# Clearing the rows behind each expert's end during attention, and unit loads in another order

**Profile.** One profiled execution on the slowest core, in us unless ns is written; L12 is line 12 of the kernel. 1 busy time (PEld: TensorE's weight loads), 2 busy tenths in 40 slices (PEclk: granted clock), 3 DMA queues, 4 the chain that ended last, 5 costly groups with the idle time before them and its releaser, 6 DMA issues.

```text
span 977.4 us, 20728 instructions
## 1 busy us (share of the span) xinstructions
PE 872.1 (89%) x7444; PEld 363.6 (37%) x7444; DVE 809.9 (83%) x1150; ACT 742.0 (76%) x1427; POOL 389.0 (40%) x750
## 2 busy tenths in 40 slices
PE   4679999999999999999999999999998748999960
PEld 2431332222333322233232223323223636888840
DVE  5799899999999899989989999998971735777746
ACT  2544899999889889988988998898886535777730
POOL 4441113462326134431713443261352164666670
PEclk9776999999999999999999999999998779999985
DMA  4352012101100201210110130011011366777726
GB/s 120 101 173 72 23 29 69 44 22 62 47 23 18 85 20 39 91 46 17 44 62 18 46 111 19 22 62 36 2 33 67 127 204 197 243 231 233 242 65 258
DMA packets 48309, 83.58 MB, mean 86 GB/s; under 512 B 11605, under 2 KB 22672, under 8 KB 48209
## 3 DMA queue, kind: packets, MB, share of 16 engines
q1 hardware_dynamic: 43216, 73.80, 24.1%
q0 software_dynamic: 4992, 8.48, 2.6%
HBM read 54.19 MB, written 29.48 MB: 86 GB/s over the span
## 4 chain that ended last, share of the span: by engine, by line
PE 56%; ACT 17%; DVE 15%; issue 5%; DMA 3%; POOL 2%; SPq 1%; DVEq 0%; POOLq 0%; ACTq 0%
PE psum L1583 18%; PE psum L1569 17%; ACT probs L929 16%; DVE nmax L1101 9%; PE psum L1725 7%; PE psum L1737 5%; PE psum L1602 2%; DMA w1u<-w_dram 2%; PE psum L1558 1%; POOL y_dram L795 1%; PE psum L1714 1%; PE psum L1747 1%; ACT pv_sb L865 1%; DVE stats L1024 1%; DMA x_sb<-in_L_attn_x 1%
## 5 line engine op out<-in xcount | busy, mean ns | idle before, releaser
L1101 DVE TENSOR_REDUCE nmax<-psum 128x1 f32<-128x1024 f32 x512 | 596.8, 1215 | 42.5 <-PE psum L1558 41.6
L929 ACT ACTIVATE probs<-psum 128x512 f32<-128x512 f32 x1024 | 559.4, 594 | 62.5 <-PE psum L1569 55.3
L1558 PE MATMUL psum<-k_stack,q_stack 48*128 48x512 bf16 x1024 | 334.1, 390 | 8.4 <-DVE nmax L1101 4.1
L1569 PE MATMUL psum<-q_stack,k_stack 51*128 51x512 bf16 x1024 | 332.0, 385 | 10.1 <-ACT probs L929 4.1
L1583 PE MATMUL psum<-probs,v_stage 128*32 128x256 f32 x4096 | 327.8, 392 | 0.7
L607 POOL CAST nmax_p<-nmax 128x8 bf16<-128x8 f32 x64 | 12.3, 192 | 390.2 <-DVE nmax L1101 390.2
L1569 PEld LDWEIGHTS psum<-q_stack,k_stack 51*128 51x128 bf16 x1024 | 72.1, 93 | 230.7 <-ACT probs L929 175.5
L1583 PEld LDWEIGHTS psum<-probs,v_stage 128*32 128x32 f32 x4096 | 81.3, 108 | 193.7 <-ACT probs L929 152.6
L795 POOL DMA_INDIRECT y_dram<-y_rows,unit_to x92 | 98.7, 1073 | 55.6 <-DVE y_rows L1397 33.5
L1379 DVE TENSOR_TENSOR hid_hl<-hid,hid_hl 128x512 fp32r<-128x512 f32 x92 | 63.6, 692 | 50.3 <-ACT hid_hl L950 48.8
L1725 PE MATMUL psum<-xuT,w1u 128*128 128x512 f32 x276 | 76.0, 429 | 19.5 <-DMA w1u<-w_dram 17.9
(11 more groups left out here) (206 smaller groups left out, 719.4 us busy)
## 6 DMA issues: line engine op xcount, KB each, us to landing
w1u<-w_dram SPq DMA_DIRECT2D x23, 514.0 KB, 4.6
w2u<-w_dram SPq DMA_DIRECT2D x23, 512.5 KB, 5.0
xu<-rows_dram SPq DMA_DIRECT2D x23, 260.0 KB, 2.8
w_dram<-w_parts SPq DMA_DIRECT2D x8, 514.0 KB
w_dram<-w_parts SPq DMA_DIRECT2D x8, 512.5 KB
w_raw<-in_L_ffn_W SPq DMA_DIRECT2D x16, 256.0 KB, 3.2
y_in<-y_dram SPq DMA_DIRECT2D x8, 512.0 KB, 6.6
q_dram<-q_parts SPq DMA_DIRECT2D x8, 384.0 KB, 2.9
```

The source lines that it names most:

```text
L929: nc.scalar.activation(probs[:, kt % RING, half * 512:(half + 1) * 512], score_bank("score", n, j), ACT.Exp, scale=SCALE).then_inc(score_r ...
L1101: nc.vector.tensor_reduce(nmax[:, m % SLOTS, qt:qt + 1], both, AX.X, ALU.max, negate=True).then_inc(max_read, 1)
L1558: ins = mm(max_bank("max", m, qt, half=half), q_stack[rows_of(s, 0, ROWS), place(s), qt * P:(qt + 1) * P], k_stack[rows_of(s, 0, ROWS), pl ...
L1569: mm(score_bank("score", n, 2 * kt + half), k_stack[rows_of(s, 0, KROWS), place(s), kt * P:(kt + 1) * P], q_stack[rows_of(s, 0, KROWS), pl ...
```

**Old kernel.**

| What | Before |
|---|---|
| time, median of 3 runs | 978.02 us (977.14 to 978.62) |
| the profiled execution | 979.23 us, its span 977.4 us |
| TensorE busy | 872.1 us (89%) |
| VectorE busy | 809.9 us (83%) |
| ScalarE busy | 742.0 us (76%) |
| GpSimd busy | 389.0 us (40%) |
| SyncE's wait for `ends_at` (line 512) | 16.4 us, once |
| TensorE's wait for `w1u` (line 1725), 760 to 835 us | 17.9 us, 3 times, 13.5 us the longest |

**Task.**

```python
mod = (_silu(c) @ wmod).reshape(4, 6, 1, -1)          # shifts, scales and gates of both halves
h = _layernorm(x) * (1 + ca) + sa
x = x + ga * attention(h)                             # softmax over 1,024 keys, 4 x 16 heads
h = _layernorm(x) * (1 + cb) + sb
weights, indices = top_k(h @ gate_w + gate_b, 2); weights = softmax(weights)
y_e = gelu(h @ W1[e] + b1[e]) @ W2[e] + b2[e]         # needed for the two chosen e only
x = x + gb * sum(weights * y_chosen)
```

**Change tried.** A clear of 1,536 rows for each of the 8 experts starts at the end of its rows of batches 0 to 2. It covers the up to 1,024 rows that batch 3 can add and 512 more. The clears are issued three, three and two at heads 60, 61 and 62, and GpSimd's sends of batch 3 wait for all of them. The eight clears of 512 rows after the totals are gone; `ends_at` is made in attention. The loads of the units are given out in another order: `load_w1(2)` comes ahead of `load_x(3)`, `load_w2(4)` and `load_w1(5)` ahead of the wait for the sent rows, and `load_x(6)` right behind `load_x(5)`.

```diff
--- before.py
+++ after.py
@@ -72,6 +72,7 @@
     EARLY = B - 1
     SHIFT_AT, OUT_AT = 6, 9
     REGION = N + BLK
+    BEHIND = 2 * S // 2 // BLK + 1
     W_LOADS = 9
     SCALE = 1.0 / float(np.sqrt(DK))
     EPS = 1e-5
@@ -429,6 +430,12 @@
                 sp.dma_start(rows_dram[ds(row, BLK), :].rearrange("(p t) c -> p (t c)", p=P),
                              no_rows[:, :, :].rearrange("p t c -> p (t c)")).then_inc(rows_cleared, 16)
 
+            def clear_behind(e):
+                row = sp.value_load(ends_at[0:1, e:e + 1], min_val=0, max_val=E * REGION - BEHIND * BLK)
+                sp.dma_start(rows_dram[ds(row, BEHIND * BLK), :].rearrange("(a p t) c -> p a (t c)", a=BEHIND, p=P),
+                             no_rows[:, :, :].rearrange("p (a t) c -> p a (t c)", a=1)
+                             .broadcast_to([P, BEHIND, BT * ROW])).then_inc(rows_cleared, 16)
+
             def store_weights(i):
                 sp.wait_ge(w_split, 2 + i)
                 for dram, parts in ((w1_dram, w1_parts), (w2_dram, w2_parts)):
@@ -453,6 +460,10 @@
                 if n + 1 < HEADS:
 
                     store_shift(n + 1)
+                if HEADS - 4 <= n < HEADS - 1:
+                    sp.wait_ge(ends_ready, 1)
+                    for e in range(E)[n - HEADS + 4::3]:
+                        clear_behind(e)
                 if n == 0:
                     for late in (6, 7):
                         load_q(0, late)
@@ -507,24 +518,22 @@
             load_w1(1)
             load_w2(1)
             load_x(2)
-            sp.wait_ge(ends_ready, 1)
-            for e in range(E):
-                clear_rows(sp.value_load(ends_at[0:1, e:e + 1], min_val=0, max_val=E * REGION))
+            load_w1(2)
             load_x(3)
-            load_w1(2)
             load_w2(2)
             load_x(4)
             load_w1(3)
             load_w2(3)
             load_w1(4)
+            load_w2(4)
             sp.wait_ge(units_ready, 1)
-            sp.wait_ge(rows_cleared, (E + 1) * 16)
+            load_w1(FULL)
             for r in range(ROW_RING):
                 sp.wait_ge(rows_sent[r], NG // ROW_RING * 2 * GT * 16)
             load_x(FULL)
-            load_w2(4)
-            for step in range(2, UNITS):
-                for load, u, loaded in ((load_x, step + 4, FULL + 1), (load_w1, step + 3, FULL), (load_w2, step + 2, FULL)):
+            load_x(FULL + 1)
+            for step in range(3, UNITS):
+                for load, u, loaded in ((load_x, step + 4, FULL + 2), (load_w1, step + 3, FULL + 1), (load_w2, step + 2, FULL)):
                     if loaded <= u < UNITS:
                         load(u)
 
@@ -783,6 +792,7 @@
             for g in (NG - 2, NG - 1):
                 link(addresses(g))
             rstd_of(3 + EARLY, slice(PT * EARLY, NT))
+            pool.wait_ge(rows_cleared, (E + 1) * 16)
             for g in (NG - 2, NG - 1):
                 for n in range(2):
                     send_rows(g, n)
@@ -1248,6 +1258,7 @@
 
             def full_blocks():
                 dve.wait_ge(score_read, scores_read("sums", 0))
+                nc.vector.tensor_tensor(ends_at[:, :], sums_so_far[:, :], e_first[:, :, 0], ALU.add).then_inc(ends_ready, 1)
                 mark(nc.vector.tensor_tensor(
                     full[:, :, :], sums_so_far[:, :].rearrange("p (e a) -> p e a", a=1).broadcast_to([P, E, blocks]),
                     block_end[:, :, :], ALU.is_ge))
@@ -1433,8 +1444,6 @@
             positions(r)
 
             dve.wait_ge(score_ready, score_at["totals",] + 1)
-            nc.vector.tensor_tensor(ends_at[:, :], score_bank("totals")[:, 0:E], e_first[:, :, 0],
-                                    ALU.add).then_inc(ends_ready, 1)
             flat_flags = flags[:, :, :].rearrange("p e j -> p (e j)")
             link(nc.vector.tensor_tensor(
                 flags[:, :, :], score_bank("totals")[:, 0:E].rearrange("p (e a) -> p e a", a=1).broadcast_to([P, E, blocks]),
```

**Estimate beforehand.** TensorE sets the pace but waits from about 770 to 820 us for SyncE's in-order loads. Gains of 13.0 us at unit 2 and 0.5 to 1 us at unit 5, with 0.5 us of stalls allowed, gave 964.8 us (961.5 to 968.5).

**Outcome.**

| | Before | After |
|---|---|---|
| time, median of 4 runs | 978.32 us (977.14 to 980.87) | 967.96 us (965.72 to 970.60) |
| the profiled execution | 979.23 us, span 977.4 us | 968.27 us, span 966.5 us |
| first product of unit 2 starts | 795.67 us | 782.75 us |
| first product of unit 5 starts | 823.17 us | 809.42 us |
| the 12 matmuls of that product | 3.04 us | 5.46 us |

The account below looks back on a forecast made before the run.

Parts of the forecast that it names:

- Where the time came from: SyncE's wait for batch 3's totals and 8.74 us of clears delay unit 2's weights; its product moves 795.67 to 782.7 us.
- the whole 13.0 us on unit 2: First product of unit 2 moves from 795.67 to about 782.7 us, 13.0 us; unit 5 adds another 0.5 to 1 us.
- The rest keeps its pace: Apart from the gains at units 2 and 5 nothing changes pace; the granted clock, 7 tenths from 757 to 806 us, stays.
- When the x of unit 5 goes out: Unit 5 needs the last row send, which leaves GpSimd at about 800.2 us and should land near 802 us.
- My start of unit 5: By the spacing of units 2 to 4, unit 5's first product starts near 809 to 810 us, not 823.17 us.
- The cost of the clears in attention: 8 clears of 0.80 MB, about 8 us per group of three, shift stores 10.5 us apart; 0.5 us of stalls allowed.
- The other side: Slow clears in attention delay the shift store behind each group: three stalls of 6 us, ending at 983 us; chance slower 0.03.

**Why the prediction was right, but for the clock.**

**Where the time came from: right, and it is the main cause.** I said that SyncE's block between unit 2's x and unit 3's x, a wait for the totals of batch 3 and 8.74 us of issuing eight clears, held up the weights of the next units, and that early clears take it away. The first product of unit 2 moved from 795.67 to 782.75 us (782.7 forecast), right behind the low part of its x on VectorE (781.96 us plus 0.68 us), as I had said, that of unit 5 from 823.17 to 809.42 us (809 to 810 forecast). The part that weighs is the issuing. With the early clears but the wait left in place and the old order, the kernel took 971.44 us against 978.43 us: 7.0 of the 10.4 us. Without the wait it took 969.87 us, and with the new order of loads 967.96 us; these last two steps, 1.6 and 1.9 us, are of the size of the spread between runs. Eight writes of 33 KB in that place kept SyncE for 8.66 us and took the time back to 974.79 us, so it is mostly SyncE's 1.1 us for each write and not their bytes: in the traces 5.2 of the 5.7 us by which full clears there hold up unit 3.

**What the prediction didn't separate.** It put the whole 13.0 us on unit 2. The new order alone starts unit 2 just as early, with the clears behind the totals, and took 977.06 us: the clears then hold up unit 3, which waits 7.63 us. The clears weigh because loads of several units queue behind them in program order, not because of unit 2 alone.

**"The rest keeps its pace": this step failed.** I forecast 964.8 us and 967.96 us were measured, though unit 5 started as forecast. I left the granted clock as it was, and it moved both ways. Ahead of unit 5 it rose: the 12 matmuls of unit 2's first product took 3.04 us in place of 5.48 us, those of unit 4's 2.96 us in place of 4.29 us, and unit 4 started 15.42 us earlier than before. Then it fell. After the change TensorE idles 3.24 and 1.46 us ahead of unit 5, the clock falls to the 1.2 GHz level, and 12 matmuls take 5.46 us where they took 3.04 us: 2.4 us given back. The lead shrank from 13.75 us at unit 5 to 11.31 us at unit 6. Unit 7's wait for its weights took 0.42 us more, and the lead stayed near 10.9 us to the end. With TensorE kept busy through that gap by 18 products of no use the 12 matmuls took 3.04 us and the kernel 964.95 us. In the trace the stretch from the start of that product to the span's end is 2.1 us shorter, and the span's end comes 1.5 us earlier, as unit 5 had started 0.6 us later in that run.

**When the x of unit 5 goes out: mis-sized.** I had the last row send landed near 802 us. In the chain of waits of the changed kernel (start, duration in us, what) it landed 3.88 us behind its start, at 803.46 us, and the x that waits for it was issued at 804.42 us:

```profile
799.58 3.88 DMA rows_dram<-row_buf,pos
...
804.42 2.83 DMA xu<-rows_dram
...
809.42 5.46 PE psum L1734 x12
```

My start of unit 5 came out right all the same: by my spacing of the units TensorE would not have been ready earlier, while in fact it was done with unit 3 at 804.05 us and waited. I had two units waiting for their weights; only unit 3 did, for 1.73 us, and the 4.7 us of idle time ahead of unit 5 stand in place of the other. That this start came out right is in part luck. And the row sends are not the only thing that holds this x back: with half of them left out it was issued 2.3 us earlier but took 2.0 us longer to land, behind 1.05 MB of weights, and unit 5 started only 0.3 us earlier.

**The cost of the clears in attention: right.** I allowed 0.5 us of stalls; the x of unit 0 was issued 0.11 us later than before. I had a group of three take about 8 us and be done before the next shift store. The first group kept the DMA engines full from 714.5 to about 721.5 us, the second from 725 to about 732 us, some 7 us each for 2.40 MB, and the next shift stores were issued at 722.04 us, behind the first group, and at 731.59 us, in the last tenths of the second.

**The other side** (the clears hold up the shift stores, 983 us) did not come about: TensorE was busy for 34.63 of 35 us around them, exactly as long as in the kernel before.

**What to carry to other kernels.**

In a queue that issues in program order, price an issue by its time on the issuing engine (here 1.1 us each with an address from a table, for 33 KB as for 266 KB) and by every load that stands behind it. Many small writes that hang on a late value are worth making larger and earlier, once an early bound of that value is known, if the DMA engines have idle time there. Where a gain makes TensorE arrive at the next wait earlier, count the wait's effect on its clock too.

**What I had not expected.**

- Eight writes of 33 KB and eight of 266 KB take SyncE the same time, 8.66 and 8.59 us. In the chain of waits of the small ones, loading an address takes 0.27 and 0.15 us and most writes 0.47 us, with pauses between.
- Bursts of 7 us at 333 to 346 GB/s beside attention, with a small store every 10 us that TensorE needs, cost TensorE nothing.
- TensorE's idle time can be filled with products of no use, and the clock stays at 1.00 where it fell to 0.51.
